# Placing the row maxima of a head pair with two transfers instead of four

## What was changed

`place_rows` issues one transfer for the high parts of both heads, to partitions 48 and 112, and one for the low parts, to partitions 49 and 113. Each transfer has 16 source partitions and two target partitions 64 apart, 8 KB. A transfer adds 16 to its semaphore, so the counts of those who wait are halved.

```diff
 def place_rows(eng, q_stack, mhi, mlo, done):
 
-    for a in range(2):
-        for n, part in enumerate((mhi, mlo)):
-            row = HALF * a + MROW + n
-            eng.dma_start(q_stack[row:row + 1, :].bitcast(F32),
-                          part[a * NT:(a + 1) * NT, :].bitcast(F32)).then_inc(done, 16)
+    for n, part in enumerate((mhi, mlo)):
+        row = MROW + n
+        eng.dma_start(q_stack[row:row + HALF + 1:HALF, :].bitcast(F32), part[:].bitcast(F32)).then_inc(done, 16)
...
-                wait(pool, rows_placed[(n - 1) % 2], 0, 0, 64 * ((n - 1) // 2 + 1))
+                wait(pool, rows_placed[(n - 1) % 2], 0, 0, 32 * ((n - 1) // 2 + 1))
...
-                    wait(pe, rows_placed[j % 2], it, 32 * UN, 64 * (j // 2 + 1))
+                    wait(pe, rows_placed[j % 2], it, 16 * UN, 32 * (j // 2 + 1))
```

## What the kernel has to compute

```python
xn = layernorm(x)
q, k, v = (xn @ W.T).reshape(B, S, 16, 16)          # for Wq, Wk, Wv
energy = einsum('bqhd,bkhd->bhqk', q, k)
attn = softmax(energy / sqrt(256), axis=-1)
out_a = einsum('bhqk,bkhd->bqhd', attn, v)
h = relu(xn @ ternary(W1).T + b1)
out_f = h @ ternary(W2).T + b2
return x + out_a + out_f
```

## The kernel as it stood

| what | value |
|---|---|
| time, median of 3 runs | 1691.96 us (1691.05 to 1692.29) |
| time of the profiled execution | 1691.96 us |
| its span | 1690.2 us |
| TensorE matmul busy | 1656.0 us (98%) |
| VectorE busy | 1498.9 us (89%) |
| ScalarE busy | 1380.1 us (82%) |
| GpSimd busy | 242.3 us (14%) |
| score matmuls with the maximum (line 1043) | 2048, 704.9 us |
| issues of row transfers (line 174) | 256, of 4.0 KB each |

### Its profile

One profiled execution on the slowest core, in us unless ns is written; L12 is line 12 of the kernel. 1 busy time (PEld: TensorE's weight loads), 2 busy tenths in 40 slices (PEclk: granted clock), 3 DMA queues, 4 the chain that ended last, 5 costly groups with the idle time before them and its releaser, 6 DMA issues.

```text
span 1690.2 us, 42597 instructions
## 1 busy us (share of the span) xinstructions
PE 1656.0 (98%) x15056; PEld 914.9 (54%) x15056; DVE 1498.9 (89%) x2702; ACT 1380.1 (82%) x2683; POOL 242.3 (14%) x535
## 2 busy tenths in 40 slices
PE   6999999999999999999999999999999999999998
PEld 5899888886544444444444444444444444444443
DVE  7655655668999999999999999999999999999991
ACT  5655645654699999999999999899999999999997
POOL 3110110110011111111111111111121111111111
PEclk9999999999999999999999999999999999999999
DMA  4345345343212121212212121212222121212110
GB/s 150 117 132 158 123 142 156 110 129 93 73 52 61 46 58 52 71 50 59 58 46 65 57 63 47 59 46 60 59 64 58 49 58 53 67 53 59 46 37 14
DMA packets 79092, 124.69 MB, mean 74 GB/s; under 512 B 11488, under 2 KB 47712, under 8 KB 78944
## 3 DMA queue, kind: packets, MB, share of 16 engines
q1 hardware_dynamic: 76640, 114.21, 23.0%
q0 software_dynamic: 2304, 8.39, 1.7%
HBM read 70.65 MB, written 50.86 MB: 72 GB/s over the span
## 4 chain that ended last, share of the span: by engine, by line
PE 71%; DMA 1%; SPq 1%; DVE 0%; issue 0%; POOL 0%; ACT 0%; POOLq 0%
PE ps_out L1062 31%; PE ps_scores L1043 20%; PE ps_maxima L187 17%; PE ps_maxima L1089 2%; DMA q_stack<-max_lo 1%; SPq L174 1%; PE ps_maxima L1077 1%; DVE max_halves L995 0%; ACT probs L937 0%; POOL max_lo L900 0%; POOL max_hi L898 0%; POOL out L924 0%; POOL Y L917 0%; ACT max_neg L944 0%; POOL o_norm L906 0%
## 5 line engine op out<-in xcount | busy, mean ns | idle before, releaser
L995 DVE TENSOR_REDUCE max_halves<-ps_maxima 128x1 f32<-128x512 f32 x2000 | 1209.2, 681 | 4.0 <-PE ps_maxima L187 3.1
L937 ACT ACTIVATE probs<-ps_scores 128x512 f32<-128x512 f32 x2048 | 1085.5, 600 | 106.9 <-PE ps_scores L1043 74.7
L1043 PE MATMUL ps_scores<-q_stack,k_stack 50*128 50x512 f32 x2048 | 704.9, 444 | 3.9 <-DMA q_stack<-max_lo 2.5
L187 PE MATMUL ps_maxima<-k_stack,q_stack 48*128 48x512 f32 x2000 | 671.5, 435 | 0.1
L1062 PE MATMUL ps_out<-probs,v_tile 128*17 128x344 f32 (+3 forms) x8192 | 591.3, 383 | 0.0
L1043 PEld LDWEIGHTS ps_scores<-q_stack,k_stack 50*128 50x128 f32 x2048 | 325.1, 185 | 230.2 <-ACT probs L937 165.2
L187 PEld LDWEIGHTS ps_maxima<-k_stack,q_stack 48*128 48x128 f32 x2000 | 317.8, 185 | 152.3 <-DVE max_halves L995 137.5
L1062 PEld LDWEIGHTS ps_out<-probs,v_tile 128*17 128x17 f32 x8192 | 163.1, 96 | 251.6 <-issue 219.3
L418 ACT ACTIVATE hf<-psA,b1c 128x512 f32<-128x512 f32 x128 | 90.1, 704 | 135.3 <-PE psA L642 134.2
L906 POOL TENSOR_TENSOR o_norm<-turned,rec 128x256 f32<-128x256 f32 x64 | 39.6, 619 | 973.0 <-DVE rec L1002 973.0
L608 DVE TENSOR_TENSOR Y<-psA,Y 128x256 f32 (+1 forms) x64 | 24.2, 419 | 77.5 <-PE psA L725 77.2
(11 more groups left out here) (87 smaller groups left out, 1018.7 us busy)
## 6 DMA issues: line engine op xcount, KB each, us to landing
qk_parts<-qk_st SPq DMA_DIRECT2D x128, 256.0 KB
q_stack<-qk_parts SPq DMA_DIRECT2D x128, 128.0 KB
k_stack<-qk_parts SPq DMA_DIRECT2D x128, 128.0 KB
v_pairs<-v_st SPq DMA_DIRECT2D x16, 544.0 KB, 6.7
v_tile<-v_pairs SPq DMA_DIRECT2D x64, 136.0 KB
xin<-x SPq DMA_DIRECT2D x16, 512.0 KB, 7.1
q_stack<-qk_parts SPq DMA_DIRECT2D x128, 64.0 KB
k_stack<-qk_parts SPq DMA_DIRECT2D x128, 64.0 KB
```

The lines of the kernel that those rows point to most:

```text
L187: return nc.tensor.matmul(bank, q_stack[rows, qt * P:(qt + 1) * P], k_stack[rows, kh * BANK:(kh + 1) * BANK], start=True, stop=True)
L937: nc.scalar.activation(pr[:, t % NP, s, :], sc[:, score_bank(it, j, 4 * t + s), :], ACT.Exp, scale=1.0 / D ** 0.5).then_inc(probs_ready, 1)
L995: nc.vector.tensor_reduce(mpart[:, j % 2, s:s + 1], mx[:, max_bank(j, n), :], AX_X, ALU.max).then_inc(maxima_taken, 1)
L1043: nc.tensor.matmul(sc[:, score_bank(it, j, s), :], ks[r][rows, kt * P:(kt + 1) * P], qs[r][rows, qh * BANK:(qh + 1) * BANK], start=True, s ...
```

## Expected

It took TensorE to bound the second stage, with 2.84 us idle; late row waits of about 3.1 us, 2.5 us on TensorE itself, gave a gain of 2.5 to 3 us, so 1689.4 us, range 1687.5 to 1693.0 us.

## Measured

New time over old: 0.9986, so close to no change.

The changed kernel takes 1690.02 us (median of 20 runs, 1688.08 to 1692.33), the kernel before 1691.93 us beside it (20 runs). The ratio is 0.9986, with a 95% interval of 0.9980 to 0.9993: a gain of 1.9 us, with 1.2 to 3.4 us inside the interval. The profiled execution took 1688.69 us, its span is 1686.9 us.

A forecast was written before the change was run, and what follows sets the result against it.

The forecast's parts named there:

- What bounds the kernel: Second stage: TensorE is the bound, busy 1242.16 of 1245.00 us, so all its idle time there is 2.84 us.
- The size: First-score weight loads: of 22 waits, 15.4 us, only about 3.1 us exceeds the ordinary 0.56 us each; gain 2.5 to 3 us.
- A few pairs, not all: Row transfers of the second stage: nearly all the 2.5 to 3 us gain comes from a few late placements.
- the slack of an ordinary pair: Row transfers: most placements are just in time; landing 0.5 us later makes some 40 of 64 pairs late by 0.3 us.
- the cost of an issue and of a landing: SyncE's queue: a two-row issue costs what a single-row one did, so the last issue comes 1.39 us earlier.
- The other side: Merged row transfer costs twice the issue time or lands 0.5 us later; kernel ends at about 1704 us; chance of slower 0.13.

## Review

### Why the prediction was right, and where it fell short

**The outcome.** The change made the kernel 1.9 us faster (1691.93 to 1690.02 us, ratio 0.9986). The main cause is that a few late row placements are no longer late: TensorE's idle time in the second stage fell from 2.84 to 0.10 us, and the 2.5 us that first scores of three pairs stood for their rows are gone. Two things in the change each bring nearly that. The awaited transfers are issued earlier: in an ordinary pair the last one starts 0.62 us after the first, where it had started after 2.15 us. With two single-row transfers, the low parts left out, the ratio was 0.9987. And in the two pairs where single-row transfers had landed late beside a packet of the instruction queue, merged ones did not: with two unneeded issues put ahead of the merged ones, so that in most pairs they came where they had come before, to 0.2 us, the ratio was still 0.9984. The two overlap; they don't add. Beside the output's store the merged form does not help: in the changed kernel the last transfer landed 3.24 to 3.57 us after its issue in all 15 such pairs, against 1.74 us as a rule elsewhere. What helps these rows is the earlier issue: they were there 3.9 to 4.2 us after the first issue of the pair, where it had been 4.4 to 5.7 us.

**What bounds the kernel.** The prediction took TensorE as the bound of the second stage and its 2.84 us of idle time as all that could be gained. That held: 2.7 us of it went, and the second stage of the profiled execution went from 1255.3 to 1252.7 us.

**The size.** It counted only what the waits for rows took beyond the ordinary 0.56 us of a weight load, 22 waits of 15.4 us becoming 3.1 us, and not the 1.4 us of every pair, which would have been 90 us. That was the step that carried it. The predicted gain was 2.5 to 3 us; the trace shows 2.7, the timed runs 1.9 with an interval of 1.2 to 3.4.

**A few pairs, not all.** It said that nearly all of it comes from a few late placements. The chain of before had five; after, it has none. TensorE itself stood in three of them, each with a 16 KB packet of the instruction queue under way.

**Where it fell short: the slack of an ordinary pair.** It took ordinary placements to be just in time, so that a transfer landing 0.5 us later would cost some 12 us. With two more issues ahead of the four of before, some 1.4 us, TensorE stood for 0.63 us in each of 63 pairs: the slack is 0.8 us. Half a microsecond more would have cost less: with the landings of before, and lateness from 3.92 + 0.8 us after the first issue on, it makes some 20 pairs late and costs 6 us, as an estimate. The sign of the mistake was in the rows: a wait that is put down to a transfer and is as long as the usual 0.56 us says who came last, not that it came late.

**Where it fell short: the cost of an issue and of a landing.** It assumed that a merged issue costs what a single-row one does, and gave as its risk that it costs double. It was shorter: 0.55 us against 0.64. And it took the landing as given, so the fault in it was not seen: the landings of 3.56 and 3.28 us of before came each in a pair with a 16 KB packet of the instruction queue. In the pair near 860 us that packet began at 860.85 us and held one engine for about 1.2 us. Two of the packets of the last row transfer came only after it. The busy time of that stretch and of the next (40 slices, then queue, kind: packets, MB, share of 16 engines):

```profile
DMA  0000000000000000000000000900000000152041
...
q8 instruction: 1, 0.02, 18.6%
q1 hardware_dynamic: 10, 0.00, 3.7%
```

```profile
DMA  0000000000000000000000040000100000000000
...
q1 hardware_dynamic: 2, 0.00, 1.5%
```

The first stretch is 860.6 to 861.0 us: slice 25 is the start of the instruction packet, and 18.6% of 16 engines in 0.4 us is 1.19 us of one engine. The second is 861.8 to 862.2 us: its two packets come from 862.03 us on, where the other ends, and 1.2 us later the rows count as landed. The merged transfer missed such a packet: with the two unneeded issues ahead, an instruction packet ran beside it in both pairs, and nothing waited. With four unneeded single-row transfers ahead, one of those landed 0.6 and 0.8 us after the merged one that was issued behind it, in the same two pairs. Not every such packet does harm: in the pairs at 508 and 994 us of before one ran at the same point, and the landing took 1.75 and 1.77 us. That single-row transfers wait because they are spread wider fits this but was not tested by itself.

**The other side.** The prediction gave 13% to a slower kernel, through double issue time or a later landing. The issue was shorter. The later landing did come, in the 15 pairs beside a store, by 1.5 us. It cost nothing because the last issue came so early: these rows landed 3.9 to 4.2 us after the first issue, and 3.92 us had been ordinary before. The prediction had a later landing only as its case for a slower kernel; that it did no harm here is luck, as far as the prediction goes. It isn't the price of merging: with two single-row transfers, the low parts left out, the landings beside a store took 3.2 to 3.4 us in 14 of the 15 pairs and 4.13 us in one. Away from the store, with four unneeded issues ahead, 63 merged landings took 1.70 to 1.77 us, against 1.76 for a single row in an ordinary pair.

### What to carry to other kernels

A wait that names a transfer is worth only what it lasts beyond the engine's ordinary idle time at that place; sum that excess, and hold it against the idle time of the engine that bounds the stage. To learn how much slack a small transfer has, put an unneeded one ahead of it and read how much of the delay arrives; that also shows the landing in every repetition. Small transfers that something waits for at once should be few, and first in their queue, and they should not follow another queue's large store by a microsecond or two.

### What the runs showed of the hardware

- **Packets.** 63 spare single-row pairs added 2016 packets to the changed kernel, 16 for a transfer of 8 pieces of 512 B. The change took away 1792 of 64 pairs, 28 a pair, so a merged transfer has (64 - 28) / 2 = 18 packets for 16 pieces: twice the data with two completion packets where there had been eight. The Trainium skill, "DMA: Bandwidth & Descriptors", "Why a DMA increments its semaphore by 16 and not by 1", says that of a transfer issued from SyncE only the engines it uses post to the semaphore when their data has landed, and that their number is the largest up to 16 that divides, on both sides, the size of the slowest dimension that isn't 1. By that rule a single row (8 source partitions) would run on 8 engines and a merged transfer (two target rows) on 2; the trace agrees in the counts, 8 and 2 completion packets. Away from a store the merged transfer landed as fast as a rule (a median of 1.74 against 1.76 us).
- **A long issue beside a store.** When GpSimd issued the output's 512 KB store 0.08 us ahead of the first row transfer, the third issue took 1.07 to 1.77 us in 14 of 15 pairs; the store moved behind, long issues were left in 2 places of the kernel, both beside an instruction packet. Two issues are done before that, so the changed kernel has one issue over 0.8 us in all. The delay is then in the landing: the second transfer landed 3.24 to 3.57 us after its issue in 15 of 15 such pairs, and in the pair read its packets moved only behind most of the store's.
- **An instruction packet in the way.** One 16 KB packet of the instruction queue took 1.19 and 0.98 us in two pairs of before, and a 4 KB transfer beside it landed in 3.2 to 3.7 us in place of 1.76 in the same two pairs of 64, in each kernel with four single-row transfers at their old place.
